# The experts' up-projection as three products of 16-bit halves

**Profile.** How to read it: one execution, slowest core, us unless ns; L and a number is a source line. 1 busy time by engine, 2 the same in 40 slices (tenths; PEclk the granted TensorE clock), 3 DMA queues, 4 the chain that set the end, 5 groups by cost and what they waited for, 6 DMA issues and landing times. The chain is left out here.

```text
span 1353.5 us, 27233 instructions
## 1 busy us (share of the span) xinstructions
PE 1179.0 (87%) x8528; PEld 816.8 (60%) x8528; DVE 770.8 (57%) x2032; ACT 522.3 (39%) x1049; POOL 433.6 (32%) x559
## 2 busy tenths in 40 slices
PE   7689999699877199999997167999969999999998
PEld 4367777565544088888886135777745555555554
DVE  5157777677764056667665784888853434344331
ACT  7445555333231035544542264655632222222221
POOL 5221112147877446555565351221200000000000
PEclk9889999878878599999999598999979999999999
DMA  9199100117246655555551930000000000000000
GB/s 177 25 312 390 43 1 2 43 54 126 91 154 212 193 161 166 157 176 159 155 162 46 370 134 12 2 1 1 2 1 1 16 17 16 1 15 15 16 16 16
DMA packets 100740, 123.77 MB, mean 91 GB/s; under 512 B 33984, under 2 KB 76051, under 8 KB 100631
## 3 DMA queue, kind: packets, MB, share of 16 engines
q1 hardware_dynamic: 86807, 87.98, 22.3%
q0 software_dynamic: 13824, 34.38, 7.3%
HBM read 61.78 MB, written 64.72 MB: 93 GB/s over the span
## 5 line engine op out<-in xcount | busy, mean ns | idle before, releaser
L1736 PE MATMUL psA<-H,B 128*128 128x512 f16 x1024 | 223.5, 379 | 0.0
L1661 DVE SCALAR_TENSOR_TENSOR H<-psA,H 128x512 f16<-128x512 f32 x128 | 88.4, 690 | 209.0 <-ACT H L1704 209.0
L1417 POOL DMA_INDIRECT y_rows<-YB,pair x160 | 155.5, 972 | 120.8 <-DVE YB L1472 61.1
L1704 ACT ACTIVATE H<-psA 128x512 f16<-128x512 f32 x128 | 76.4, 597 | 253.1 <-PE psA L1736 253.1
L1736 PEld LDWEIGHTS psA<-H,B 128*128 128x128 f16 x1024 | 100.3, 98 | 119.2
L1527 PE MATMUL psH<-W,XT 128*128 x640 | 166.9, 384 | 0.0
L1078 POOL DMA_INDIRECT x_rows<-XN,slot_s x128 | 130.3, 1018 | 55.2 <-issue 54.9
L866 ACT ACTIVATE PHT<-psT 128x512 f16<-128x512 f32 (+1 forms) x192 | 93.8, 521 | 120.1 <-PE psT L926 119.9
L807 DVE TENSOR_REDUCE mx<-psS 128x8 fp32r<-128x616 f32 x128 | 101.6, 795 | 53.5 <-PE psS L905 51.6
L814 DVE TENSOR_TENSOR PLT<-psT,PHT 128x512 f16<-128x512 f32 (+1 forms) x192 | 109.5, 597 | 26.2 <-ACT PHT L866 26.2
L1527 PEld LDWEIGHTS psH<-W,XT 128*128 128x128 f32 x640 | 110.6, 193 | 8.8 <-issue 0.2
(11 more groups left out here) (218 smaller groups left out, 2124.8 us busy)
## 6 DMA issues: line engine op xcount, KB each, us to landing
XG<-x_rows SPq DMA_DIRECT2D x160, 134.0 KB, 2.6
y_rows<-zero_row SPq DMA_DIRECT2D x4, 4096.0 KB, 27.4
G<-y_rows SPq DMA_DIRECT2D x7, 2048.0 KB, 10.3
x_rows<-zero_row SPq DMA_DIRECT2D x33, 134.0 KB, 3.2
X<-in_x SPq DMA_DIRECT2D x8, 512.0 KB, 6.4
QT<-in_w SPq DMA_DIRECT2D x1, 4096.0 KB, 17.7
out_x<-OUT SPq DMA_DIRECT2D x8, 512.0 KB, 2.9
y_rows<-YB,pair POOLq DMA_INDIRECT x160
```

The costliest lines, as they stand in the source:

```text
L1417: pool.indirect_dma_start(y_rows[:, :], bass.IndirectOffsetOnAxis(ap=pair[u // HALF][:, u % HALF:u % HALF + 1], axis=0), YB[u][:], None, b ...
L1661: dve.scalar_tensor_tensor(out=H[layer][1][:, o], in0=psA[k % 4][:], scalar=0.0, in1=H[layer][0][:, o], op0=ALU.max, op1=ALU.subtract).the ...
L1704: act.activation(H[layer][0][:, o], psA[k % 4][:], ACT.Relu).then_inc(hi, 1)
L1736: last = pe.matmul(psA[k % 4][:], W[:, c, o * P:(o + 1) * P], src[part][:, c], start=n == 0, stop=n == 2 * n_in - 1)
```

**Old kernel.**

| what | value |
|---|---|
| time, median of 3 runs | 1354.96 us (1352.48 to 1355.86) |
| profiled execution: time, span | 1355.24 us, 1353.5 us |
| mean granted TensorE clock | 0.932 |
| PE, PEld, DVE, ACT, POOL busy in the span | 87%, 60%, 57%, 39%, 32% |
| `route`: first work, first and last scatter's start | 260.53, 284.65, 462.33 us |
| `experts`: first matmul | 469.56 us |

**Computes.**

```python
x = x + xattn0(layernorm(x), ctx, ctx, mask)
x = x + ffn0(layernorm(x))          # below
x = x + xattn1(layernorm(x), ctx, ctx)
x = x + ffn1(layernorm(x))
...
scores = softmax(xf @ Wg)                        # [4096, 32]
weights, indices = top_k(scores, 4)
for e in range(32):
    tok, w = ...                                 # tokens that chose e, at most 2048
    h = silu(xf[tok] @ W1[e]) * (xf[tok] @ W3[e])  # 256 -> 128, twice
    y = y.at[tok].add((h @ W2[e]) * w[:, None])  # 128 -> 256
out = y + silu(xf @ Ws1) * (xf @ Ws3) @ Ws2
```

**Modification.** W1 and W3 get a place that is larger by four chunks at its front (`spare`); the output projection's weights of `attend` lie in that part until then. In `route`, ACT first sums the absolute values of all weights (8 passes), from which a power of two is worked out. From the third group on, ACT and DVE then turn each chunk of fp32 weights into two fp16 halves (high, and the scaled weight less high), written in place one chunk behind the words that are still to be read. The rows that are scattered hold two fp16 halves of each normalised value instead of fp32, in as many bytes: ACT writes the high half, DVE subtracts for the low one. In `experts`, four fp16 matmuls with the identity turn the halves, ACT copies 512 values instead of 256, and the up-projection is six fp16 matmuls (high by high, high by low, low by high, for each half of the width). The scale is undone in the Silu and in the DVE product. Small tiles of `route` and `experts` move to other places.

```diff
+        def sizes(self, act, lo, hi):
+            n = 2 * CHUNK
+            for i in range(lo, hi):
+                act.wait_ge(self.sized, i)
+                act.activation(self.spare.bitcast(BF16), self.whole[:, i * n:(i + 1) * n, :].rearrange("p i n -> p (i n)"),
+                               ACT.Abs, accum_out=self.sums[:, i:i + 1]).then_inc(self.sized, 1)
...
+        def high(self, act, i):
+            act.wait_ge(self.scaled, 1)
+            act.wait_ge(self.low_s, i)
+            act.activation(self.halves[:, i * CHUNK:(i + 1) * CHUNK, 0, :], self.whole[:, i * CHUNK:(i + 1) * CHUNK, :],
+                           ACT.Identity, scale=self.scale[:, 0:1]).then_inc(self.high_s, 1)
+        def low(self, dve, i):
+            dve.wait_ge(self.high_s, i + 1)
+            dve.scalar_tensor_tensor(out=self.halves[:, i * CHUNK:(i + 1) * CHUNK, 1, :],
+                                     in0=self.whole[:, i * CHUNK:(i + 1) * CHUNK, :], scalar=self.scale[:, 0:1],
+                                     in1=self.halves[:, i * CHUNK:(i + 1) * CHUNK, 0, :],
+                                     op0=ALU.mult, op1=ALU.subtract).then_inc(self.low_s, 1)
...
     def route(...):  # vector
+                def rows_low(m, u):
+                    dve.wait_ge(rows_hi, m + 1)
+                    dve.tensor_tensor(halves[u][:, :, D:2 * D], XC[u][:], halves[u][:, :, 0:D],
+                                      ALU.subtract).then_inc(rows_s, 1)
...
                     place(m, u)
+                    rows_low(m, u)
                     if m == 0:
+                        W13.power(dve, own)
                         gate(1, 1)
+                    if m == 1:
+                        W13.spread_out(dve)
...
+                    if m >= 1 and m + 1 < MACROS:
+                        for i in (2 * m - 2, 2 * m - 1):
+                            W13.low(dve, i)
...
                 gate(0, 0)
+                W13.reach(dve)
...
                 last.then_inc(plan_s, 1)
+                for i in range(2 * MACROS - 4, CHUNKS_OF_W):
+                    W13.low(dve, i)
...
     # route, scalar
-                    act.activation(XN[u][:, :, 0:D], XC[u][:], ACT.Copy).then_inc(rows_s, 1)
+                    act.activation(halves[u][:, :, 0:D], XC[u][:], ACT.Copy).then_inc(rows_hi, 1)
...
+                    if m >= 1 and m + 1 < MACROS:
+                        for i in (2 * m - 2, 2 * m - 1):
+                            W13.high(act, i)
+                act.wait_ge(W13.loaded, 16 * 2 * KC)
+                W13.sizes(act, 0, 4)
                 turned_out(0, 0)
+                W13.sizes(act, 4, 6)
                 exps(0)
+                W13.sizes(act, 6, CHUNKS_OF_W // 2)
                 turned_out(1, 1)
...
     # experts
-        XT = [space(st, "XT", [P, KC, P]) for _ in range(2)]
+        XT = [in_ctx("XT", [P, 2, KC, P // 2], F16) for _ in range(2)]
-        psX = [banks(st, "psX", [P, KC, P]) for _ in range(2)]
+        psX = [banks(st, "psX", [P, 2, KC, P]) for _ in range(2)]
...
-                    act.activation(SG[u % 2][:], psH[u % 2][:, 0:HID], ACT.Silu).then_inc(silu_s, 1)
+                    act.activation(SG[u % 2][:], psH[u % 2][:, 0:HID], ACT.Silu,
+                                   scale=W13.scale[:, 1:2]).then_inc(silu_s, 1)
...
-                    dve.tensor_tensor(HB[u % 2][:], SG[u % 2][:], psH[u % 2][:, HID:], ALU.mult).then_inc(h_out, 1)
+                    dve.scalar_tensor_tensor(out=HB[u % 2][:], in0=psH[u % 2][:, HID:], scalar=W13.scale[:, 1:2],
+                                             in1=SG[u % 2][:], op0=ALU.mult, op1=ALU.mult).then_inc(h_out, 1)
...
-                    for c in range(KC):
-                        last = pe.transpose(psX[u % 2][:, c], XG[:, u, c * P:(c + 1) * P], ident[:])
+                    rows = XG[:, u, 0:D].bitcast(F16).rearrange("p (k c n) -> p k c n", k=2, c=KC)
+                    for k in range(2):
+                        for c in range(KC):
+                            last = pe.matmul(psX[u % 2][:, k, c], rows[:, k, c], ident_h[:], start=True, stop=True)
...
-                    for c in range(KC):
-                        last = pe.matmul(psH[v][:], XT[v][:, c], w13[c][:, ds(e * (2 * HID), 2 * HID)],
-                                         start=c == 0, stop=c == KC - 1)
+                    terms = [(c, x, k) for c in range(KC) for x, k in ((0, 0), (0, 1), (1, 0))]
+                    for i, (c, x, k) in enumerate(terms):
+                        last = pe.matmul(psH[v][:], XT[v][:, x, c], w13[c][:, ds(e * (2 * UNIT) + k * UNIT, UNIT)],
+                                         start=i == 0, stop=i == len(terms) - 1)
```

More of the change, by code:

```diff
@@ L56 @@
 TOP_AT = 4
+UNIT = 2 * HID
+CHUNK = 4
+CHUNKS_OF_W = KC * EXPERTS // CHUNK
 CONVERT_AT = tuple(range(24, 72, 3)) + tuple(range(100, 124, 3))
@@ L150, in build @@
     ident_b = always("ident_b", [P, P], BF16)
+    ident_h = always("ident_h", [P, P], F16)
     ones = always("ones", [P, P])
@@ L484, in products, with __init__, enter, load_up @@
                 last.then_inc(self.q_done, 1)
+    class ExpertWeights:
+        def __init__(self, stack):
+            self.words = space(stack, "W13", [P, CHUNK + KC * EXPERTS, UNIT])
+            self.spare = self.words[:, 0:CHUNK, :].rearrange("p i n -> p (i n)")
+            self.whole = self.words[:, CHUNK:, :]
+            self.halves = self.words[:, 0:KC * EXPERTS, :].bitcast(F16).rearrange("p i (k n) -> p i k n", k=2)
+            self.sums = space(stack, "w_sums", [P, CHUNKS_OF_W // 2])
+            self.top = space(stack, "w_top", [P, 1])
+            self.most = space(stack, "w_most", [1, 1])
+            self.exp = space(stack, "w_exp", [1, 1], I32)
+            self.bits = space(stack, "w_bits", [1, 2], I32)
+            self.pair = space(stack, "w_pair", [1, 2])
+            self.scale = space(stack, "w_scale", [P, 2])
+            self.loaded = nc.alloc_semaphore("experts_weights_loaded")
+        def enter(self, psE):
+            self.psE = psE
+            self.sized, self.topped, self.turned, self.paired, self.spread_s, self.scaled, self.high_s, self.low_s = (sem(s) for s in (
+                "w_sized", "w_topped", "w_turned", "w_paired", "w_spread", "w_scaled", "w_high", "w_low"))
+        def load_up(self, sp):
+            for c in range(KC):
+                for j, n in enumerate(("w1", "w3")):
+                    sp.dma_start(self.whole[:, c * EXPERTS:(c + 1) * EXPERTS, j * HID:(j + 1) * HID],
+                                 a[n][:, c * P:(c + 1) * P, :].rearrange("e p h -> p e h")).then_inc(self.loaded, 16)
+        def sizes(self, act, lo, hi):
[4 more added lines that the diff above has]
+                               ACT.Abs, accum_out=self.sums[:, i:i + 1]).then_inc(self.sized, 1)
+        def reach(self, dve):
+            dve.wait_ge(self.sized, CHUNKS_OF_W // 2)
+            dve.tensor_reduce(self.top[:], self.sums[:], X_AXIS, ALU.add).then_inc(self.topped, 1)
+        def turn_top(self, pe):
+            pe.wait_ge(self.topped, 1)
+            pe.transpose(self.psE[0:1, 0:P], self.top[:], ident[:]).then_inc(self.turned, 1)
+        def power(self, dve, own):
+            dve.wait_ge(self.turned, 1)
+            own.done(dve.tensor_reduce(self.most[:], self.psE[0:1, 0:P], X_AXIS, ALU.max))
+            own.done(dve.tensor_scalar(self.exp[:], self.most[:].bitcast(I32), 23, None, ALU.arith_shift_right))
+            own.done(dve.tensor_scalar(self.exp[:], self.exp[:], 15, None, ALU.max))
+            dve.tensor_scalar(self.bits[:, 0:1], self.exp[:], -1, 268, ALU.mult, ALU.add)
+            own.done(dve.tensor_scalar(self.bits[:, 1:2], self.exp[:], -14, None, ALU.add))
+            dve.tensor_scalar(self.pair[:].bitcast(I32), self.bits[:], 23, None,
+                              ALU.logical_shift_left).then_inc(self.paired, 1)
+        def spread(self, pe):
+            pe.wait_ge(self.paired, 1)
+            pe.matmul(self.psE[:, 0:2], ones[0:1, :], self.pair[:], start=True, stop=True).then_inc(self.spread_s, 1)
+        def spread_out(self, dve):
+            dve.wait_ge(self.spread_s, 1)
+            dve.tensor_copy(self.scale[:], self.psE[:, 0:2]).then_inc(self.scaled, 1)
+        def high(self, act, i):
[9 more added lines that the diff above has]
+                                     op0=ALU.mult, op1=ALU.subtract).then_inc(self.low_s, 1)
@@ L583, in _ @@
                         dve.tensor_scalar(minus_ident[:], ident[:], -1.0, None, ALU.mult)
+                        dve.tensor_copy(ident_h[:], ident[:])
                     if m == 0:
@@ L715, in combine, with attend @@
         st.close()
-    def attend(w, masked, clear_outputs, load_ahead):
+    def attend(w, masked, clear_outputs, ahead):
         st = ExitStack()
@@ L725, in attend @@
         rden = space(st, "rden", [P, HEADS])
+        room = carver(ahead.spare) if ahead else lambda name, shape: space(st, name, shape)[:]
         CX = [space(st, "CX", [P, HEADS, HD]) for _ in range(2)]
```

(63 more changed lines are left out.)

**Estimate beforehand.** PE was taken to bound the experts' stage and POOL's scatters routing. 32 us back, less 4 for the later first scatter, less 9 for delayed scatters, made 19 us faster: 1336 us, with 1320 to 1350 for 8 times in 10.

**After the run.** The kernel now needs 0.7% more time.

| | before | after |
|---|---|---|
| time, median | 1355.03 us (1352.48 to 1358.43) | 1364.57 us (1360.73 to 1367.88) |
| ratio, 95% interval | | 1.007 (1.0053 to 1.0087) |
| span of the profiled execution | 1353.5 us | 1364.9 us |
| `route`: first and last scatter's start | 284.65, 462.33 us | 289.28, 478.30 us |
| `experts`: first matmul | 469.56 us | 485.67 us |

The change made the kernel slower by 0.7%, about 9.5 us. The two profiles account for it by stage: `experts` starts 16.1 us later, and from its first matmul to its last turn it is 4.8 us shorter (260.5 against 265.3 us). That leaves 11.3 of the 11.4 us by which the spans differ (the execution that was profiled after the change took 1366.66 us, 2 us above its median). Of the 16.1 us 0.35 arise ahead of `route`, whose first statistics are that much later.

A forecast was written before the change was run, and what follows sets the result against it.

The forecast's parts named there:

- 32 us back in the stage of the experts: Experts' stage: 160 tiles, each 0.20 us shorter on PE, give about 32 us back.
- 13 lost in routing: Routing: first scatter 4 us later, plus 9 us for subtractions delaying POOL, taken off the gain.
- A tile would take 1.40 us on TensorE: Experts' stage: up-projection 0.65 us, turning the halves 0.22, 640 fp32 columns 0.53; 1.40 us against 1.60 before.
- TensorE would still set the pace, as VectorE needed 1.05 us a tile and POOL 1.27: Experts' stage: POOL's 0.97 us plus 0.30 of issue and DVE's 1.05 us a tile stay below PE's 1.40.
- The first scatter would start 4 us later: Routing: ACT's eight sums delay the second group's copy and ranks some 3 us; the first rows' low half adds 1.
- Twenty-four subtractions would delay POOL by 7 to 12 us: Routing: 24 new DVE subtractions of about 1.2 us beside the scatters delay POOL 0.3 to 0.5 us each.
- The weight conversion itself hides in idle ACT and DVE: Routing: turning the weights into fp16 halves fits into idle ACT and DVE time; no cost was entered.
- The step of 1.27 us from scatter to scatter: Routing: POOL's scatters follow each other every 1.27 us from 284.65 to 462.33 us, so POOL binds it.
- The way to slower, given a chance of 0.08: POOL's scatters or ACT and DVE hand-overs hold tiles at 1.58 us, routing loses 24 and 4 us: 1380 us; slower 0.08.

**Why the prediction was wrong.**

It was forecast that the kernel would get 19 us faster, to 1336 us: 32 us back in the stage of the experts, 13 lost in routing. It got 9.5 us slower. The main cause is the stage of the experts, which gave back 4.8 us of the 32: chores on VectorE, on TensorE's own queue and, by the trace, on ScalarE made it 30 us longer than undisturbed tiles would have. The preparation in routing cost 16.1 us in the profile, 3 more than forecast. Point by point:

- **A tile would take 1.40 us on TensorE.** Right. Undisturbed tiles stood 1.42 us apart, against 1.63 before, and the 16-bit matmuls took 0.43 ns a column here as in the last stage, at granted clocks of 1.00 and 0.99. For 159 distances that is a gain of 33 us.
- **TensorE would still set the pace, as VectorE needed 1.05 us a tile and POOL 1.27.** This step failed. It compared averages with 1.40 us. From first to last turn of a gated tile the stage took 256.2 us, 30 more than 159 times 1.42; before the change it took 260.0 us, 1 more than 159 times 1.63. Three things came into the open, none of them in the sum:
  - VectorE's row numbers and gates, 0.8 us in one burst every fourth tile. They held up the gated product, for which TensorE waited 0.17 us and then 0.15 for issue where nothing else disturbed it. With the burst spread over four tiles, ratio and stage fell (1.007 to 1.0038; 256.2 to 248.8 us), and one run of the same edit on the kernel before changed nothing that showed (1349.79 beside 1350.98 us).
  - TensorE's queue, which loads eight registers in 0.69 us once for every eight tiles. It did so before, hidden behind 1.63 us a tile. With 18 of the 20 loads left out, on top of the spread burst, the pairs of 1.68 and 1.73 us vanished and the ratio was 0.9996, the stage 239.4 us.
  - Nearly 14 us remain: some 10 of them in the stretches where ScalarE converts weights for the last stage (1.55 us a tile in one of them), some 2 in the first ten tiles. These are read from the trace; no run isolated them, and that the conversions cause their share is not shown by an experiment.
- **The first scatter would start 4 us later.** Right: 4.6 us, 0.35 of them from ahead of routing. The eight sums (2.1 us each with the reading of the sum) made the second group's copy 3 us late, and the rows' subtraction took 1.2 us.
- **Twenty-four subtractions would delay POOL by 7 to 12 us.** Right in size, 11.3 us from first to last scatter, but about half by the mechanism named, so the size was in part luck. The scatters became 5.4 us longer in all (135.7 against 130.3 us); one that met a subtraction took 2.17 us instead of 0.97. The Trainium skill, GPSIMD Engine Reference, section Specifications, says that POOL shares its SBUF interfaces with VectorE and contends with operations that have two SBUF inputs; the trace agrees, with that number. Nearly all of this came from the eight subtractions of the rows: without the sixteen of the weights the scatters still took 135.2 us. Most of the other half was a new wait of 4.06 us, as the third group's rows came behind the first weights on VectorE. **"The weight conversion itself hides in idle ACT and DVE"** thus failed in part: with VectorE's low halves of the weights left out, the time from first to last scatter was 182.9 us, with the rows' halves and the sums left out too 177.2, against 189.0 with all and 177.7 before. The step of 1.27 us from scatter to scatter, from which POOL was taken to bind routing, is that of undisturbed ones; over all 127 it was 1.40 us before.
- **The way to slower, given a chance of 0.08, had POOL or the hand-overs of ScalarE and VectorE in charge at 1.58 us a tile, giving back only 3 us, and POOL losing 28 us.** Its first half came close: the tiles averaged 1.61 us and VectorE's burst is such a hand-over, but TensorE's own queue is not in it. Its second half was too large, 28 us against 16.1, so it ended at 1380 us where 1364.57 was measured.

With the preparation left out and the burst spread, the kernel took 1336.55 us (ratio 0.9895). So there is something to gain, though that kernel leaves out work that the result needs, and what ate the gain is accounted for except for the conversions and the start of the stage.

**What to carry to other kernels.**

An engine that is busy 20 of 20 us can hide chores that come round more rarely than once a tile, as it did here at 1.63 us. Before taking an eighth off its pace, list those chores (bursts on the engines that feed it, register loads on its own queue, work squeezed in from other stages) and lay each beside the slack of a single tile at the new pace; averages over many tiles say nothing about them. A preparation that is put into a stage bound by another queue is not free because its engine has idle time: here it cost 4.06 us where it stood ahead of that queue's next batch in program order, and up to 1.20 us for each operation of that queue that it ran beside and held up. Where the profile names who ended a wait, compare the end of that operation with what else the queue was doing: one of the waits here was put down to VectorE and was a register load.

**What the runs showed of the hardware that was not expected.**

- A load of eight registers from SBUF occupied TensorE's queue for 0.59 to 0.93 us. It cost nothing that showed where a tile took 1.63 us with one register operation and one ALU operation for the up-projection, and about 0.57 us (1.68 and 1.73 instead of twice 1.42) where it took 1.42 us with four register operations.
- When TensorE's queue had been held up, by a wait for VectorE (0.17 us behind a burst) or by a register load (0.34 us), another 0.15 to 0.21 us of issue stood ahead of the weight load that followed the delayed one, so the hold-up cost more than its own length.
- A scatter of POOL that started with VectorE's subtraction of 1.22 us took 2.17 us instead of 0.97, longer by about the whole subtraction.
